# Six projected tiles ahead of the first scores, and three reorderings around it

## The edit

Six tiles instead of four are projected before the first scores (OPENING), and the statistics of the late tiles are taken between the opening's tiles. The steps that project the other ten are 0, 1, 4, 6 and so on, and the stores of a chunk come one step earlier. In each step SyncE issues the load of head n + 3 ahead of the wait for the maxima of n + 1, and a store after both; VectorE normalises the next tile after the first maxima group instead of the fourth. In the back phase the second pair sums with their moments, and the normalising of a finished chunk, move from before the product `act` to the end of VectorE's step. Without a new DMA and with the same matmuls, only the order of the work and its PSUM banks change; the first scores wait for the opening's last readers of their banks.

```diff
--- before.py
+++ after.py
@@ -44,8 +44,9 @@
 S_STEPS = NB * NSH
 UNIT_STEPS = S_STEPS + NB * UNITS_FF
 MIX_AT = (5, 15, 26, 37)
-SIDE_AT = (0, 1, 2, 3, 5, 7, 9, 11, 13, 15, 17, 19)
-STORE_AT = (5, 13, 21)
+SIDE_AT = (0, 1, 4, 6, 8, 10, 12, 14, 16, 18)
+STORE_AT = (4, 12, 20)
+OPENING = NT - len(SIDE_AT)
 CONSTANTS = 14
 LOADS, LOAD = 10, 1512
 LATE = NE * NW - LOADS * LOAD
@@ -99,7 +100,7 @@
 
     def first_half(n):
 
-        return SIDE_AT.index(n) + TPB if n in SIDE_AT else None
+        return SIDE_AT.index(n) + OPENING if n in SIDE_AT else None
 
     def second_half(n):
 
...
@@ -217,12 +219,12 @@
             sp.wait_ge(s.const, CONSTANTS)
             sp.dma_start(m.router_raw[:, :, 0:NE], dram.routerT.rearrange("(k p) n -> p k n", p=P)).then_inc(s.router_in, 16)
             for n in range(ATT):
+                if n + 3 < ATT:
+                    load(n + 3)
+                if n + 1 < ATT:
+                    maxima(n + 1)
                 if n in STORE_AT:
                     store_parts(STORE_AT.index(n) + 1)
-                if n + 1 < ATT:
-                    maxima(n + 1)
-                if n + 3 < ATT:
-                    load(n + 3)
                 if n >= ATT - LOADS:
                     lo = LATE + (n - ATT + LOADS) * LOAD
                     sp.dma_start(m.experts[:, lo:lo + LOAD], dram.experts[:, lo:lo + LOAD]).then_inc(s.experts_in, 16)
@@ -261,10 +263,10 @@
             pool.wait_ge(s.const, 9 + BUF)
             nc.gpsimd.memset(m.router_raw[:], 0.0).then_inc(s.const, 1)
             rotated(0)
-            for t in range(1, TPB):
+            for t in range(1, OPENING):
                 rotated(t)
                 part_low(t - 1)
-            part_low(TPB - 1)
+            part_low(OPENING - 1)
             for n in range(ATT):
                 mask(n, 0)
                 if second_half(n - 1) is not None:
@@ -333,16 +335,18 @@
             nc.scalar.copy(wh[:, :, D:QKV], w_raw[:, :, D:QKV]).then_inc(s.qkv_wh, 1)
             xn_high(1)
             a.wait_ge(s.const, 9)
-            for t in range(TPB):
+            for t in range(OPENING):
                 v_copy(t)
-                if t + 2 < TPB:
-                    xn_high(t + 2)
                 if t:
                     part_high(t - 1)
                     part_mid(t - 1)
-            part_high(TPB - 1)
-            part_mid(TPB - 1)
-            deviation(TPB, NT)
+                if t + 2 < OPENING:
+                    xn_high(t + 2)
+                if t == 0:
+                    deviation(TPB, OPENING)
+            deviation(OPENING, NT)
+            part_high(OPENING - 1)
+            part_mid(OPENING - 1)
             nc.scalar.preload_act_table(ACT.Exp)
             max_copy(0)
             for n in range(ATT):
@@ -384,7 +388,7 @@
                 nc.vector.reciprocal(rstd[:, lo:hi], dev[:, lo:hi]).then_inc(s.a_rstd, 1)
 
             def normed(tile):
-                v.wait_ge(s.a_rstd, 2 if tile >= TPB else 1)
+                v.wait_ge(s.a_rstd, 1 + (tile >= TPB) + (tile >= OPENING))
                 if tile >= 2:
                     v.wait_ge(s.a1_tr, tile - 1)
                 nc.vector.tensor_scalar(xn[tile % 2][:], m.x[:, tile, :], mv[:, tile, 0:1], rstd[:, tile:tile + 1], ALU.subtract, ALU.mult).then_inc(s.a1_xn, 1)
@@ -460,21 +464,31 @@
             weight_low(1, D, QKV)
             xn_low(1)
             v.wait_ge(s.rope_in, 16)
-            for t in range(TPB):
+            for t in range(OPENING):
+                if t + 2 < OPENING:
+                    normed(t + 2)
                 rotate_q(t)
                 rotate_k(t)
-                if t + 2 < TPB:
-                    normed(t + 2)
-                    xn_low(t + 2)
+                if t == OPENING - 1:
+                    for late in range(OPENING + 2 * (t - 1), NT):
+                        moments(late)
                 if t:
                     remainder(t - 1)
-            remainder(TPB - 1)
-            for t in range(TPB, NT):
-                moments(t)
+                if t + 2 < OPENING:
+                    xn_low(t + 2)
+                if t == 0:
+                    for early in range(TPB, OPENING):
+                        moments(early)
+                elif t < OPENING - 1:
+                    for late in range(OPENING + 2 * (t - 1), OPENING + 2 * t):
+                        moments(late)
+                if t == 1:
+                    inverse(1, TPB, OPENING)
             for k in range(RA):
                 maxima(0, k)
+            remainder(OPENING - 1)
             split_maxima(0)
-            inverse(1, TPB, NT)
+            inverse(2, OPENING, NT)
             for k in range(RA):
                 maxima(1, k)
             for n in range(ATT):
@@ -483,6 +497,8 @@
                     maxima(n + 2, 0)
                 if n + 1 < ATT:
                     split_maxima(n + 1)
+                if first_half(n) is not None:
+                    normed(first_half(n))
                 if ahead:
                     maxima(n + 2, 1)
                 if ahead:
@@ -491,8 +507,6 @@
                     rotate_q(second_half(n))
                 if ahead:
                     maxima(n + 2, 3)
-                if first_half(n) is not None:
-                    normed(first_half(n))
                 if ahead:
                     maxima(n + 2, 4)
                 if first_half(n) is not None:
@@ -515,11 +529,7 @@
 
         @block.tensor
         def _(pe):
-            def spare(*key):
-                before = places[key][1]
-                if before is None:
-                    return
-                kind, i = before
+            def read(kind, i):
                 if kind == "xn":
                     pe.wait_ge(s.a1_xl, i + 1)
                 if kind == "q":
@@ -535,6 +545,10 @@
                 if kind == "ctx":
                     pe.wait_ge(s.ctx_ready, i + 1)
 
+            def spare(*key):
+                if places[key][1] is not None:
+                    read(*places[key][1])
+
             def turn_norm(tile):
                 pe.wait_ge(s.a1_xn, tile + 1)
                 spare("xn", tile)
@@ -566,6 +580,8 @@
                     pe.wait_ge(s.qs_in[n % BUF], 64 * (n // BUF + 1))
                 if n * RA + k >= 3:
                     pe.wait_ge(s.row_max, n * RA + k - 2)
+                else:
+                    read(*opened[k])
                 out = score_bank(n, k)
                 for o, h in enumerate(hs):
                     nc.tensor.matmul(out[:, o * w:(o + 1) * w], qs[n % BUF][0:KS, h, i * P:(i + 1) * P], ks[n % BUF][0:KS, 0:w], start=True, stop=False)
@@ -584,6 +600,8 @@
                     pe.wait_ge(s.max_in[n % BUF], 32 * (n // BUF + 1))
                 if n * RB + r >= 2:
                     pe.wait_ge(s.exps, n * RB + r - 1)
+                else:
+                    read(*opened[3 + r])
                 for o, h in enumerate(hs):
                     last = nc.tensor.matmul(scoreT_bank(n, r)[:, o * w:(o + 1) * w], ks[n % BUF][0:KM, j * P:(j + 1) * P], qs[n % BUF][0:KM, h, j * P:T], start=True, stop=True)
                 last.then_inc(s.scoresT, 1)
@@ -592,6 +610,8 @@
                 pe.wait_ge(s.masked, n * TPB + j + 1)
                 if j == 0 and n:
                     pe.wait_ge(s.ctxT_ready, n)
+                if j == 0 and not n:
+                    read(*opened[5])
                 for h in range(G):
                     last = nc.tensor.matmul(ps_o[h * HB:(h + 1) * HB, j * P:T], m.v_pad[:, n // HKV * TPB + j, n % HKV, :], weights(n, j)[:, h, 0:T - j * P],
                                             start=j == 0, stop=j == TPB - 1)
@@ -607,20 +627,20 @@
             pe.wait_ge(s.const, 7)
             turn_norm(0)
             turn_norm(1)
-            for t in range(TPB):
+            for t in range(OPENING):
                 if t == 0:
                     pe.wait_ge(s.qkv_wl, 1)
                 product(t, "q", 0, D, s.q_done)
+                if 0 < t < OPENING - 1:
+                    turn_norm(t + 1)
                 if t == 0:
                     pe.wait_ge(s.qkv_wl, 2)
                 product(t, "kv", D, QKV, s.kv_done)
                 if t:
                     turn_rotated(t - 1)
-                if t + 2 < TPB:
-                    turn_norm(t + 2)
-            turn_rotated(TPB - 1)
             for k in range(RA):
                 scores(0, k)
+            turn_rotated(OPENING - 1)
             for k in range(3):
                 scores(1, k)
             turn_maxima(0)
@@ -1592,17 +1612,8 @@
                         inverse(norms[kind, c])
                         for t in range(TPB):
                             normalize(norms[kind, c], t, row(c, t), x_row(c, t), ready)
-                c = final_chunk(k - 1)
-                if c is not None:
-                    inverse(norms["final", c])
-                    for t in range(TPB):
-                        normalize(norms["final", c], t, row(c, t), row(c, t), s.final_yn)
```

(33 more changed lines are left out.)

## The program it belongs to

```python
x = x + layernorm(attention(layernorm(x)))       # 32 query heads, 8 key heads, 16 wide, causal, rotary
x = x + layernorm(experts(layernorm(x)))         # 16 experts, best 2 of them, and a shared one
x = x + layernorm(masked_matrix(layernorm(x)))   # x @ (mask * (w2 @ w1).T) + b2, then gelu
x = x + layernorm(lora_mlp(layernorm(x)))        # 1376 hidden, rank 16

q, k, v = x @ Wq.T, x @ Wk.T, x @ Wv.T
q, k = q * cos + rotate_half(q) * sin, k * cos + rotate_half(k) * sin
attn = softmax(where(causal, q @ k.T / sqrt(16), min))
out = (attn @ v) @ Wo.T
```

## Where the time went without the edit

| what | before |
|---|---|
| median of 3 runs | 1463.83 us |
| profiled execution, its own time | 1467.06 us |
| its span in the trace | 1465.3 us |
| TensorE (PE) busy | 1264.1 us, 86% |
| VectorE (DVE) busy | 836.7 us, 57% |
| ScalarE (ACT) busy | 637.4 us, 43% |
| GpSimd (POOL) busy | 297.0 us, 20% |
| mean granted TensorE clock | 0.935 |

### Profiler output for the unedited kernel

How to read it: one execution, slowest core, us unless ns; L and a number is a source line. 1 busy time by engine, 2 the same in 40 slices (tenths; PEclk the granted TensorE clock), 3 DMA queues, 4 the chain that set the end, 5 groups by cost and what they waited for, 6 DMA issues and landing times. The chain is left out here.

```text
span 1465.3 us, 19907 instructions
## 1 busy us (share of the span) xinstructions
PE 1264.1 (86%) x6983; PEld 897.1 (61%) x6983; DVE 836.7 (57%) x1636; ACT 637.4 (43%) x1172; POOL 297.0 (20%) x329
## 2 busy tenths in 40 slices
PE   5399899989788788629999899998999799799997
PEld 4255455555344366416666477877787687687886
DVE  4576677676567356552222255657856747646644
ACT  2135454554455634303333244555453645436433
POOL 3112232232222212112222102012111402301100
PEclk9589999999899889859999999999999999999999
DMA  4321311311334213474444545416434322222240
GB/s 160 105 58 29 96 40 43 94 41 43 93 106 133 71 51 144 172 301 135 149 146 152 192 119 200 145 65 190 171 135 145 102 85 97 84 94 87 87 136 36
DMA packets 89553, 165.88 MB, mean 113 GB/s; under 512 B 10672, under 2 KB 51152, under 8 KB 87152
## 3 DMA queue, kind: packets, MB, share of 16 engines
q1 hardware_dynamic: 83136, 143.90, 29.3%
q0 software_dynamic: 6320, 20.71, 5.1%
HBM read 117.13 MB, written 47.19 MB: 112 GB/s over the span
## 5 line engine op out<-in xcount | busy, mean ns | idle before, releaser
L432 DVE TENSOR_REDUCE row_max<-ps_banks 128x1 f32<-128x512 f32 (+3 forms) x352 | 218.1, 638 | 107.8 <-PE ps_banks L572 105.9
L313 ACT ACTIVATE weightsT<-ps_banks 128x512 f32<-128x512 f32 (+1 forms) x352 | 184.8, 562 | 148.4 <-PE ps_banks L588 146.4
L571 PE MATMUL ps_banks<-k_stack,q_stack 96*128 96x256 bf16 (+3 forms) x512 | 145.5, 319 | 37.8 <-DMA k_stack<-k_stack 36.8
L242 POOL TENSOR_SCALAR_AFFINE_SELECT weightsT<-weightsT 128x512 f32<-128x512 f32 x128 | 79.7, 635 | 300.9 <-ACT weightsT L313 300.9
L588 PE MATMUL ps_banks<-q_stack,k_stack 98*128 98x256 bf16 (+3 forms) x512 | 133.1, 312 | 6.3 <-DMA q_stack<-maxT 3.4
L1473 ACT CAST act_h<-act 128x512 fp32r<-128x512 f32 x60 | 37.1, 619 | 174.6 <-DVE act L1627 174.6
L77 PE MATMUL ps_up<-xc,gate_up_h 128*128 128x512 f32 x240 | 98.9, 412 | 16.3 <-DVE act L1627 16.3
L572 PE MATMUL ps_banks<-causal,ident 128*128 128x128 bf16 x512 | 103.9, 228 | 0.0
L596 PE MATMUL ps_banks<-weightsT,v_pad 128*32 128x512 f32 (+3 forms) x1024 | 101.7, 471 | 1.2 <-POOL weightsT L242 1.2
L1153 PE MATMUL slot_ps_g<-experts,slot_xT 128*128 x376 | 95.3, 397 | 7.4 <-issue 1.3
L77 PE MATMUL ps_gate<-xc,gate_up_h 128*128 128x512 f32 x240 | 95.8, 399 | 4.6 <-ACT silu L1460 2.3
(11 more groups left out here) (249 smaller groups left out, 2632.4 us busy)
## 6 DMA issues: line engine op xcount, KB each, us to landing
slot_y<-slot_y SPq DMA_DIRECT2D x47, 256.0 KB, 2.8
raw_g<-folded_g SPq DMA_DIRECT2D x17, 512.0 KB, 3.3
xc<-xnT SPq DMA_DIRECT2D x8, 1024.0 KB, 8.7
wo_raw<-folded_g SPq DMA_DIRECT2D x16, 512.0 KB, 3.4
experts<-in_experts SPq DMA_DIRECT2D x10, 756.0 KB, 4.4
q_parts<-qkT_parts SPq DMA_DIRECT2D x48, 128.0 KB
q_stack<-q_parts SPq DMA_DIRECT2D x32, 192.0 KB
experts<-in_experts SPq DMA_DIRECT2D x2, 2364.0 KB, 10.8
```

What stands on the lines that cost most here:

```text
L242: nc.gpsimd.affine_select(out=weights(n, j)[:, :, 0:P], in_=weights(n, j)[:, :, 0:P], compare_op=ALU.is_ge, fill=0.0, base=0, pattern=[[0, ...
L313: nc.scalar.activation(weights(n, j)[:, hs[0]:hs[-1] + 1, 0:w], scoreT_bank(n, r)[:, 0:len(hs) * w].rearrange("p (h n) -> p h n", n=w), AC ...
L432: nc.vector.tensor_reduce(row_max[n % 2][:, at:at + (len(hs) - 1) * TPB + 1:TPB], score_bank(n, k)[:, 0:len(hs) * w].rearrange("p (h n) -> ...
L571: nc.tensor.matmul(out[:, o * w:(o + 1) * w], qs[n % BUF][0:KS, h, i * P:(i + 1) * P], ks[n % BUF][0:KS, 0:w], start=True, stop=False)
```

## Forecast, written ahead of the run

The prediction took TensorE as nearly always busy in the attention steps, so its waits could be won. Opening 9, attention waits 22 and back phase 9 made 40 us, cut a little: 1428 us, range 1407 to 1450.

## On the chip

The edit saved 4.0% of the run time.

The changed kernel takes 1406.44 us (median of 4 runs, 1404.39 to 1410.27) against 1464.82 us for the kernel before on the same chip: a ratio of 0.960, 95% interval 0.9575 to 0.9625, so 58.4 us less by the medians. The profiled executions are 62.6 us apart (1465.3 and 1402.7 us).

What follows compares the result with a forecast made beforehand.

Steps and rivals of the forecast that it cites:

- 40 us of parts: Whole kernel: 9 us net from the opening, 22 us from attention waits and 9 us from the back phase.
- the sum over the attention: Attention steps: two tiles' products leaving, some 13 us, and waits for normalised rows and keys, counted as 22 us.
- 13 for the tiles: Attention steps: two tiles moved into the opening's gap take out some 13 us of products, transposes and a wait.
- 22 for the waits: Attention steps: TensorE's waits for normalised rows and for keys mostly go, 32 us together, of which 22 us counted.
- 70% of 32 us of waits: Attention steps: only this share, 22 us, was counted since VectorE and ScalarE then come nearer to the limit.
- Normalising earlier: Ten tiles left in attention steps: should lose most of about 16 us of TensorE's waits for normalised rows.
- Loads ahead of the wait for maxima: Attention steps: earlier loads, with stores after them, should take most of 15.9 us of TensorE's waits for keys.
- The opening: Before the first scores: two more tiles fill TensorE's 20.91 us gap, saving some 13 us; first scores about 4 us later.
- The back phase: TensorE's five waits for VectorE's product act, 16.3 us together: moving pair sums and final normalising behind it gains 9 us.
- The way to the other side: First chunk's stores slip 12 us, loads block the queue, late moments hold ScalarE: 1475 us; chance of slower 0.07.

## Review

### Why the time fell by more than was forecast

The forecast was 1428 us (1407 to 1450), 40 us of parts less a little; measured were 1406.44 us, 58.4 us less than before. Direction, places and the engine that sets the pace were right. The failed step is the sum over the attention: it priced a wait of TensorE at its own length and put the granted clock at nothing. What a wait cost here was the wait and, often, slower matmuls behind it, and that second price was some 20 us.

- **Main cause.** TensorE sets the pace of the attention and of the back phase; the change took waits from it, and the clock that had fallen behind them came back. From the first scores to the last transposed ones the attention fell from 435.2 to 378.9 us: 26.2 us less idle, and 30.1 us less busy. Of the busy time some 20 us are the granted clock, 0.93 before and 0.98 after, and some 10 us two tiles' products, which moved into a gap ahead of the first scores. The forecast had 35 us for this stretch (13 for the tiles, 22 for the waits); the 21 us that are missing are about what the clock gave. That the forecast counted only 70% of 32 us of waits is not where it failed: 33.8 us of waits for keys and normalised rows went, and idle time fell by 26.2 us.
- **The proof of the clock's part.** With the normalising of a tile alone put back behind VectorE's fourth group of maxima, waits of 1.6 us returned, four of six in a row were followed by 7 us at a mean clock of 0.76 (1.7 us lost each), and the kernel took 1424.9 us. With TensorE kept busy through the same waits by spare transposes, the clock stayed at 1.00 behind all six, and the time from one head's context transposes to the next was 12.1 us each time instead of up to 13.7 us. So the fall is shown to come from the standing idle. The total did not gain: 1423.89 us, since the attention got only 3.8 us shorter and the rest as much longer. How much of the 58 us the clock made is read from the traces of before and after, not from that run's total: in the kernel before, eight falls of 1.7 us behind waits for normalised rows make 13.6 of the some 20 us. That the rest hangs on the other waits of the attention was not tested by filling them.
- **The Trainium skill on this.** "TensorE: Matmul & The Clock Gate", Part 1, "What's actually happening", says that a gate sets the array's clock by how busy it has lately been, with 1.2 and 2.4 GHz as its two states. The traces agree: 0.76 behind a wait of 1.58 us left empty, 1.00 behind the same wait filled.
- **Normalising earlier** was put at 16 us of waits, 70% of it counted, 11 us. Put back, it cost 16.5 us, by the ratio of each run to the kernel before on its own chip: in the attention 10.9 us more idle, the 11 us that were counted, and 8.2 us more busy time, which were not.
- **Loads ahead of the wait for maxima** were also put at 11 us. With SyncE's old order alone put back the kernel took 1425.65 us, 16.7 us slower by the ratios. Steps without a tile took mostly 10.4 instead of 9.3 us; one took 16.5 us, as behind its wait of 2.60 us the clock was at 0.52 for 10.6 us.
- **The opening** was put at 13 us won and 4 lost. The loss was about right: the first scores came 5.3 us later. The gain holds something that the sum did not have. With the opening cut back to four tiles, a chunk's last tile was projected only just ahead of its stores, so SyncE waited 4.8 us before each, and the next chunk's keys came late with them; the three intervals from one head's context transposes to the next that hold these stores took 21.4, 21.3 and 24.9 us. With two tiles more ahead they took 14.6, 11.0 and 17.8 us at the same place of the stores, and the kernel went from 1421.54 to 1406.91 us. That the change also stores one step sooner added nothing to that: 1406.91 us without it, 1406.44 us with it.
- **The back phase** was put at 9 us. It got 10.9 us shorter: TensorE's wait for VectorE's product act fell from 16.3 to 1.7 us, other waits grew, 5.6 us net, and 5.3 us came from busy time at 0.99 instead of 0.98. With the second pair sums, their moments and the final normalising alone put back ahead of that product the kernel took 1422.6 us, and that wait was 15.8 us.
- **The way to the other side**, stores late and the queue blocked by loads, came in one small part at most: the waits for maxima grew from 3.4 to 8.8 us, and with SyncE's old order put back they were still 6.1 us.

The four parts undone one at a time (the earlier normalising, SyncE's order, the six tiles, the back phase) cost 16.5, 16.7, 11.1 and 10.7 us by the ratios, 55 us together, beside 58 us for all. Each of them is uncertain by 7 to 9 us, so that the sums agree says little on how the parts add up. What stays open is why three of eleven like waits in the kernel before were followed by no fall of the clock, and why the time behind the attention grew by 3.6 us when the waits were filled.

### What to carry to other kernels

Where TensorE sets the pace, price a wait of it at its own length and then look at the granted clock in the microseconds behind it; here 26.2 us less idle time came with some 20 us less lost to the clock. Look for the waits that come back elsewhere, too: of 33.8 us of waits removed, 7.6 us did, though VectorE was at 75% where TensorE was at 97%. And where a later transfer waits for data made in side work, ask how many steps ahead of the transfer that work ends, not only what it costs.

### What was not expected of the hardware

A wait of 1.6 us between stretches of full work was followed by a fall of the clock in eight of eleven cases, to a mean of 0.76 over the next 7 us; behind one wait of 2.60 us it was 0.52 over 10.6 us. Matmuls of no use, 13 transposes in 1.64 us, kept it at 1.00 in the same place.
